# Scores kept with eight heads side by side in HBM, and the sum of the expert rows moved from POOL to VectorE

## The chip, the cores and the metric

The kernel runs on all 8 cores of one Trainium2 chip. Each core takes 2048 of the 16384 tokens, and no core talks to another. The time is the device time of the slowest core, in microseconds (us). A profile is one execution, recorded by the hardware on that core.

## The reference

One transformer layer on x of shape (2, 8192, 1024). The first half is attention over a window of 17 neighbouring keys, 16 heads of 64; the second half is a mixture of 8 experts, two for each token, with a shared expert.

```python
q = ln(silu(x @ Wq))                       # per head
k = ln(silu(x @ Wkv[:, :C])); v = silu(x @ Wkv[:, C:])
wp = silu(x @ Wwin + bwin)                 # width and sharpness of each head's window
scores[l, h, w] = sum_d q[l, h, d] * k_pad[l + w, h, d] / 8     # w = 0..16
attn = softmax(scores - (1 - sigmoid((width - |w - 8|) * sharp)) * 10000)
x = layernorm(x + silu((sum_w attn[..., w] * v_pad[l + w]) @ Wout))
# feed-forward: two experts of eight per token
out = sum_e rw[t, e] * (silu(x @ Wg[e]) * (x @ Wu[e])) @ Wd[e]
out = out + (silu(x @ Sg) * (x @ Su)) @ Sd
x = layernorm(x + out)
```

## The kernel before

All engines run programs written out by hand, which meet at semaphores. Nothing reorders them: each engine, and each queue of DMA issues (SP's and POOL's), takes its instructions in the order of the loops.

**Attention** runs in 27 steps s. The tokens lie in 19 tiles of 112 queries (the last has 32). In step s the projections for a later unit are made, the scores of tile s - 4, the softmax of tile s - 5 and the weighted values of tile s - 6. For a tile, TensorE (`scores`, L765) multiplies the queries with 128 keys for each of 16 heads, into two PSUM banks and in two halves w; ScalarE copies each half to SBUF (`scores_out`, L1655 and L1656), and SP stores it in a table `scdram` in HBM (L507), one row of 2048 numbers for each query. Query p needs the keys p to p + 16, a band along the diagonal. SP reads the band back (L531) with a row step of 2049 instead of 2048, so that each row starts one key later. It comes as 17 numbers for each of 16 heads. SP also loads the table `rkb` of key statistics (L493); it does so ahead of the band for three tiles in four, and behind it when i4 % 4 == 0.

VectorE does `softmax_a` (L1215 to L1227), ScalarE a tanh in place of the exponential (L1678), and VectorE `softmax_b` (L1234 to L1242), which leaves probabilities `prb` in bf16. SP scatters these along the diagonals of a zeroed table `awdram` (L518) and loads it as full rows (L543), which TensorE turns and multiplies with the values. POOL makes the penalty of the window in `pen` (`penalty_a`, `penalty_b`, L1862 to L1881) and starts casts of the experts' weights from HBM to HBM, a megabyte each (L1946).

**The feed-forward** has 39 tiles of 128 expert rows: gather (L2014), gate and up (L1004), then down, whose weighted rows are stored in `ydram` (L623).

**The last part** has 16 tiles m of 128 tokens. SP has loaded the tokens (L611). TensorE makes the shared expert's down product (L1090), VectorE adds it from PSUM (`shared_down_out`, L1552 and L1555). POOL gathers the two expert rows of each token from `ydram` (`gather_y`, L2038, two gathers of 512 KB, three tiles of buffers), adds them (L2055), and VectorE adds the result to the token with an accumulated row sum (`residual2`, L1562). ScalarE squares (L1803), VectorE finishes the variance (`variance2`, L1571 to L1574), POOL makes the reciprocal root (`rstd2`, L2004 to L2007), ScalarE normalizes (L1811), SP stores (L631). POOL's order in tile m is: gathers of tile m + 2, which wait for `residual2` of tile m - 1; the wait for the gathers of tile m; the sum; `rstd2` of tile m - 1.

Of the kernel before, what the change touches and what calls it, by code (L numbers as in the profile page):

```python
# [21 lines left out]
NH = 16  # L22
D = 64
K17 = 17
# [101 lines left out]
def build_program():  # L126
# [44 lines left out]
    with contextlib.ExitStack() as st:  # L171
# [13 lines left out]
        def sem(name):  # L185
# [189 lines left out]
        v_xg, v_h, v_y, v_sh, v_u2, v_var2 = (  # L375
            sem("v_xgT"), sem("v_h"), sem("v_y"), sem("v_shdown"), sem("v_resid2"),
            sem("v_var2"))
        g_ys, g_rs2 = sem("g_ysum"), sem("g_rstd2")

        a_P, a_S, a_wp, a_wps = (sem("a_proj"), sem("a_scores"), sem("a_wp"),  # L380
                                 sem("a_wpsilu"))
# [78 lines left out]
        def prog_sync(sp):  # L460
# [37 lines left out]
            for s in range(NS):  # L498
                i4, i5 = at_tile(s, 4), at_tile(s, 5)
                if i4 is not None:  # L500
                    n = nq(i4)
                    for w in range(2):

                        if i4 >= 3 and w == 0:
                            sp.wait_ge(m_g[(i4 - 3) % 2], 16 * ((i4 - 3) // 2 + 1))
                        sp.wait_ge(a_S, 2 * i4 + w + 1)
                        sp.dma_start(out=bass.AP(sc_dram[i4 % 3].tensor, 1024 * w,  # L507
                                                 [[2048, n], [1, 1024]]),
                                     in_=sw[w][0:n, :]).then_inc(m_sw[w], 16)
                if i5 is not None:  # L510

                    n = nq(i5)
                    if i5 == 0:
                        sp.wait_ge(m_zero, 48)
                    if i5 >= 3:
                        sp.wait_ge(m_wide[(i5 - 3) % 2], 16 * ((i5 - 3) // 2 + 1))
                    sp.wait_ge(v_sm, i5 + 1)
                    sp.dma_start(out=bass.AP(aw_dram[i5 % 3].tensor, 0,  # L518
                                             [[2049, n], [128, NH], [1, K17]]),
                                 in_=view(prb[i5 % 2], 0, [[K17, NH], [1, K17]], n)  # L520
                                 ).then_inc(m_sca, 16)
                if i4 is not None:
                    n = nq(i4)
                    if i4 >= 2:

                        sp.wait_ge(v_sm, i4 - 1)
                    if i4 % 4:
                        load_table(i4)
                    sp.wait_ge(m_sw[0], 16 * (i4 + 1))
                    sp.wait_ge(m_sw[1], 16 * (i4 + 1))  # L530
                    sp.dma_start(out=view(band[i4 % 2], 0, [[K17, NH], [1, K17]], n),  # L531
                                 in_=bass.AP(sc_dram[i4 % 3].tensor, 0,
                                             [[2049, n], [128, NH], [1, K17]])
                                 ).then_inc(m_g[i4 % 2], 16)
                if i4 is not None and i4 % 4 == 0:
                    sp.wait_ge(m_kt[(i4 // 4) % 2], 16 * (i4 // 8 + 1))
                    load_table(i4)
                if i5 is not None:
                    n = nq(i5)
                    sp.wait_ge(m_sca, 16 * (i5 + 1))  # L540
                    if i5 >= 2:
                        sp.wait_ge(p_at, 2 * (i5 - 2) + 2)
                    sp.dma_start(out=wide[i5 % 2][0:n, :],  # L543
                                 in_=bass.AP(aw_dram[i5 % 3].tensor, 0,
                                             [[2048, n], [1, 2048]])
                                 ).then_inc(m_wide[i5 % 2], 16)
                mt = turn_of(s)
                if mt is not None:
                    sp.wait_ge(v_x1, mt + 1)

                    sp.dma_start(out=bass.AP(x1_dram.tensor, 128 * mt * E,
                                             [[E, 128], [1, E]]),
                                 in_=xr[mt % 3][:]).then_inc(m_x1[mt % 3], 16)
                    sp.wait_ge(g_hi, mt + 1)
                    sp.dma_start(out=bass.AP(xb_dram.tensor, 128 * mt * E,
                                             [[E, 128], [1, E]]),
                                 in_=xhi[mt % 2][:]).then_inc(m_hi[mt % 2], 16)
                nxt = TOKTILE_AT.get(s - 6)
                if nxt is not None:
                    if nxt >= 3:  # L560
                        sp.wait_ge(v_lo, nxt - 2)
                    load_x(nxt)
                for place in range(5):
                    for k in fill_steps(s, place):
                        store_hidden(k)
                if s % 4 == 3 and s < 20:
                    u = s // 4
                    sp.wait_ge(g_kt, u + 1)
                    nj = 4 if u < 4 else 3
                    sp.dma_start(out=bass.AP(kt_dram[u].tensor, 0,  # L570
                                             [[32, 116], [116 * 32, nj], [1, 32]]),
                                 in_=view(kt[u % 2], 0, [[32, nj], [1, 32]], 116)
                                 ).then_inc(m_kt[u % 2], 16)
# [529 lines left out]
        def prog_vector(v):  # L1103
# [94 lines left out]
                              view(pV, 0, [[TQ, 4], [1, n]])).then_inc(v_av, 1)  # L1198

            def b3(t, n):  # L1200
                return view(t, 0, [[K17, NH], [1, K17]], n)

            def heads(t, base, n):

                return view(t, base, [[1, NH], [0, K17]], n)

            def softmax_a(i):
                n = nq(i)
# [3 lines left out]
                v.wait_ge(m_rk[i % 2], 16 * (i // 2 + 1))  # L1212
                if j == 0:
                    v.wait_ge(g_kt, u + 1)
                chain(v.tensor_tensor(L, L, view(rkb[i % 2], 0, [[1, NH], [32, K17]], n),  # L1215
                                      ALU.mult))
                chain(v.tensor_tensor(L, L, heads(rqs[u % 2], 16 * j, n), ALU.mult))
                if i in (0, NAT - 1):
                    z = 0 if i == 0 else 1
                    chain(v.tensor_tensor(  # L1220
                        b3(bden, n), heads(alq, 16 * z, n),
                        view(valid, K17 * z, [[0, NH], [1, K17]], n), ALU.mult))
                    chain(v.tensor_tensor(L, L, b3(bden, n), ALU.add))
                v.wait_ge(g_pen, i + 1)
                chain(v.tensor_tensor(L, L, b3(pen[i % 2], n), ALU.add))
                chain(v.reduce_max(smx[0:n, 0:16], L, AX.X))
                v.tensor_tensor(L, L, heads(smx, 0, n), ALU.subtract).then_inc(v_L, 1)  # L1227

            def softmax_b(i):
# [5 lines left out]
                chain(v.reciprocal(b3(bden, n), b3(bden, n)))  # L1235
                chain(v.scalar_tensor_tensor(L, L, 1.0, b3(bden, n),
                                             ALU.add, ALU.mult))
                chain(v.reduce_sum(smx[0:n, 16:32], L, AX.X))
                chain(v.reciprocal(smx[0:n, 32:48], smx[0:n, 16:32]))
                if i >= 2:  # L1240
                    v.wait_ge(m_sca, 16 * (i - 1))
                v.tensor_tensor(b3(prb[i % 2], n), L, heads(smx, 32, n),  # L1242
                                ALU.mult).then_inc(v_sm, 1)

            def unit_stats(u):
# [312 lines left out]
            def residual2(m):  # L1558
                X = xrow(m)
                v.wait_ge(v_sh, m + 1)  # L1560
                v.wait_ge(g_ys, m + 1)
                v.scalar_tensor_tensor(X, ybuf(m, 0), 1.0, X, ALU.bypass,  # L1562
                                       ALU.add, accum_out=ust2[:, m:m + 1]
                                       ).then_inc(v_u2, 1)

# [20 lines left out]
        def prog_scalar(a):  # L1586
# [63 lines left out]
            def scores_out(i, w):  # L1650
                n = nq(i)
                a.wait_ge(p_S, 4 * i + 2 * w + 2)
                if i:
                    a.wait_ge(m_sw[w], 16 * i)
                a.copy(sw[w][0:n, 0:512], pS[0][0:n, :])  # L1655
                a.copy(sw[w][0:n, 512:1024], pS[1][0:n, :]).then_inc(a_S, 1)  # L1656

            def window_out(i):
                n = nq(i)
# [161 lines left out]
        def prog_gpsimd(q):  # L1821
# [33 lines left out]

            def penalty_a(i):
                n = nq(i)
                P = view(pen[i % 2], 0, [[K17, NH], [1, K17]], n)
                sh = shp[i % 2]
                q.wait_ge(a_wps, i + 1)  # L1860

# [4 lines left out]
                                       4.75, 5.25, ALU.mult, ALU.add))  # L1866
                if i >= 2:
                    q.wait_ge(v_L, i - 1)
                gchain(q.tensor_tensor(P, view(sh, 0, [[1, NH], [0, K17]], n),
                                       view(rel, 0, [[K17, NH], [1, K17]], n),  # L1870
                                       ALU.subtract))
                q.tensor_tensor(P, P, view(sh, 16, [[1, NH], [0, K17]], n),
                                ALU.mult).then_inc(g_z, 1)

            def penalty_b(i):
                n = nq(i)
                P = view(pen[i % 2], 0, [[K17, NH], [1, K17]], n)
                q.wait_ge(a_pen, i + 1)
                gchain(q.tensor_scalar(P, P, 1.0, PEN / 2, ALU.subtract, ALU.mult))
                q.wait_ge(m_rk[i % 2], 16 * (i // 2 + 1))  # L1880
                q.tensor_tensor(P, P, view(rkb[i % 2], 16, [[1, NH], [32, K17]], n),  # L1881
                                ALU.add).then_inc(g_pen, 1)

            def high_part(m):
# [166 lines left out]
            for m in range(NTT):  # L2051
                if m + 2 < NTT:
                    gather_y(m + 2)
                q.wait_ge(m_yg[m % 3], 32 * (m // 3 + 1))
                q.tensor_tensor(ybuf(m, 0), ybuf(m, 0), ybuf(m, 1),  # L2055
                                ALU.add).then_inc(g_ys, 1)
                if m:
                    rstd2(m - 1)
            rstd2(NTT - 1)
# [115 lines left out]
```

## Time and profile before

| | |
|---|---|
| median of 3 runs | 1115.03 us (1114.31 to 1117.78) |
| the profiled execution | 1117.56 us |
| span of its slowest core, core 2 | 1115.7 us |
| the spans of the other cores | 1090.7 to 1113.0 us |
| busy: PE, DVE, ACT, POOL | 840.7, 461.1, 334.1, 295.8 us |
| granted TensorE clock, mean of core 2 | 0.883 of full speed |

The span goes from the first to the last instruction of core 2. PE is TensorE, DVE VectorE, ACT ScalarE, POOL GpSimd, and SPq the DMA issues of SyncE. A busy share is a mean over stages of different kinds, so the stretches are read one by one. "Landing" is the time from the issue of a DMA to its completion.

### The profile page before, as it was taken

How to read it: one execution, taken by the hardware profiler on the slowest of the kernel's cores; microseconds unless marked ns; L12 is line 12 of the kernel's file. 1: busy time of each engine (PE TensorE's matmuls, PEld its weight loads, DVE VectorE, ACT ScalarE, POOL GpSimd, SP SyncE). 2: the span in 40 equal slices, each digit the busy share in tenths (PEclk: the TensorE clock that was granted, in tenths of full speed). 3: DMA queues.
4: the chain of work that ended last, by engine and by line, in shares of the span. 5: the costliest groups of instructions: out<-in, count | busy, mean ns of one | idle time of the engine just before them, and what ended most of it. 6: DMA issues, size and time to landing. Idle time of an engine off the chain costs nothing.

```text
span 1115.7 us, 19153 instructions; the slowest of 8 cores (1090.7 to 1115.7 us)
## 1 busy us (share of the span) xinstructions
PE 840.7 (75%) x5706; PEld 449.3 (40%) x5783; DVE 461.1 (41%) x952; ACT 334.1 (30%) x602; POOL 295.8 (27%) x419
## 2 busy tenths in 40 slices
PE   1974877788788667753888998699999939975650
PEld 1542544455445445532444443355555413432210
DVE  1223434655465546553554536233233213423344
ACT  0231324244444433342321231022222213312333
POOL 3011212422222322233111001222222000058885
PEclk9987978789989798876998998899999979988885
DMA  9996886887699779869626137868866889778883
GB/s 164 164 162 128 114 143 95 150 164 167 119 168 168 146 154 144 172 134 207 149 70 176 58 95 292 286 139 140 140 139 213 186 290 323 298 248 261 263 284 132
DMA packets 122099, 196.44 MB, mean 176 GB/s; under 512 B 74996, under 2 KB 84852, under 8 KB 117300
## 3 DMA queue, kind: packets, MB, share of 16 engines
q1 hardware_dynamic: 103412, 123.91, 40.4%
q0 software_dynamic: 18592, 71.31, 35.2%
q8 instruction: 54, 0.88, 0.3%
q14 instruction: 41, 0.34, 0.1%
HBM read 174.14 MB, written 87.38 MB: 234 GB/s over the span
## 4 chain that ended last, share of the span: by engine, by line
PE 45%; DMA 22%; DVE 10%; issue 9%; POOL 8%; ACT 4%; SPq 1%; DVEq 1%; ACTq 0%; POOLq 0%
PE ps L1004 15%; DMA scdram<-sw 7%; PE ps L668 5%; PE ps L679 4%; PE ps L872 4%; PE ps L864 4%; DMA ydram<-yb 4%; PE ps L691 3%; DMA xg<-xbdram,toki 3%; DMA rkb<-ktdram 3%; POOL XT L2055 2%; DVE bden L1235 2%; DMA WK<-Wk 2%; DMA SU<-Su 2%; POOL sil L2005 2%
## 5 line engine op out<-in xcount | busy, mean ns | idle before, releaser
L1004 PE MATMUL ps<-wall,xgT 128*128 x605 | 138.5, 382 | 1.7 <-issue 0.7
L1090 PE MATMUL ps<-SD,hs 128*128 128x512 bf16 x251 | 71.0, 446 | 37.3 <-DVE xs L1555 19.7
L1004 PEld LDWEIGHTS ps<-wall,xgT 128*128 128x128 bf16 x624 | 59.9, 98 | 66.4 <-issue 3.1
L668 PE MATMUL ps<-XT,WQ 128*128 128x448 bf16 (+1 forms) x320 | 70.7, 373 | 16.9 <-DMA WK<-Wk 16.9
L668 PE MATMUL ps<-XT,WK 128*128 128x464 bf16 (+1 forms) x320 | 80.8, 407 | 0.0
L864 PE MATMUL ps<-XT,SG 128*128 128x512 bf16 x245 | 63.7, 404 | 22.3 <-DMA SU<-Su 16.1
L1004 PE MATMUL ps<-wall,XT 128*128 x258 | 63.5, 403 | 21.6 <-ACT yb L1796 13.9
L1527 DVE TENSOR_TENSOR hb<-sil,ps 128x512 bf16<-128x512 f32 x39 | 26.8, 688 | 115.1 <-ACT sil L1778 115.1
L679 PE MATMUL ps<-WV,XT 128*128 128x512 bf16 x286 | 72.3, 399 | 2.7 <-issue 1.6
L2014 POOL DMA_INDIRECT xg<-xbdram,toki x39 | 37.4, 960 | 136.4 <-PE ps L985 111.7
L789 PE MATMUL ps<-sb_ident,wide 112*128 112x112 bf16 (+1 forms) x304 | 25.1, 236 | 59.5 <-DVE att L1191 55.3
L1778 ACT ACTIVATE sil<-ps 128x512 f32<-128x512 f32 x39 | 23.3, 597 | 134.5 <-PE ps L1004 134.5
L872 PE MATMUL ps<-XT,SU 128*128 128x512 bf16 x252 | 62.6, 391 | 1.1 <-DVE lgall L1290 0.5
L1215 DVE TENSOR_TENSOR band<-band,rkb 112x272 f32<-112x272 f32 (+1 forms) x19 | 15.3, 806 | 108.6 <-DMA band<-scdram 57.7
L1090 PEld LDWEIGHTS ps<-SD,hs 128*128 128x128 bf16 x256 | 27.6, 111 | 80.6 <-issue 61.4
L1648 ACT ACTIVATE kr<-ps 128x464 bf16<-128x464 f32 (+1 forms) x40 | 21.0, 526 | 128.1 <-PE ps L668 128.1
L691 PE MATMUL ps<-WO,XT 128*128 128x512 bf16 x243 | 58.3, 379 | 0.7
L1940 POOL TENSOR_SCALAR ust<-ust 128x1 f32<-128x1 f32 x16 | 4.5, 281 | 202.7 <-DVE ust L1269 202.7
L1540 DVE TENSOR_SCALAR yb<-ps,probs 128x512 f32<-128x512 f32 x39 | 29.2, 750 | 68.0 <-DMA ydram<-yb 37.9
L1298 DVE TENSOR_TENSOR hsb<-sil,ps 128x512 bf16<-128x512 f32 x32 | 21.9, 685 | 73.8 <-PE ps L872 70.8
L1702 ACT ACTIVATE sil<-ps 128x512 f32<-128x512 f32 x32 | 19.1, 596 | 104.4 <-PE ps L864 101.6
L1004 PEld LDWEIGHTS ps<-wall,XT 128*128 128x128 bf16 x264 | 27.0, 102 | 57.7 <-issue 34.6
(246 smaller groups left out, 1571.1 us busy)
## 6 DMA issues: line engine op xcount, KB each, us to landing
ydram<-yb SPq DMA_DIRECT2D x39, 512.0 KB, 3.8
scdram<-sw SPq DMA_DIRECT2D x36, 448.0 KB, 11.7
wall<-wgbdram SPq DMA_DIRECT2D x7, 2048.0 KB
xr<-x SPq DMA_DIRECT2D x16, 512.0 KB, 10.2
x1dram<-xr SPq DMA_DIRECT2D x16, 512.0 KB, 7.0
wide<-awdram SPq DMA_DIRECT2D x18, 448.0 KB, 5.4
wgbdram<-Wg POOLq DMA_DIRECT2D x7, 1024.0 KB, 13.9
wgbdram<-Wu POOLq DMA_DIRECT2D x7, 1024.0 KB, 15.7
```

The costliest lines, as they stand in the source:

```text
L668: ins = pe.matmul(pP[use % 2][:, 0:w], W[:, 1024 * c + 128 * k:1024 * c + 128 * k + 128], xt(k, col, w), start=k == 0, stop=k == 7)
L679: ins = pe.matmul(pP[use % 2][:], xt(k, TQ * i, 128), WV[:, 1024 * k + 512 * gi:1024 * k + 512 * gi + 512], start=k == 0, stop=k == 7)
L691: ins = pe.matmul(pP[use % 2][:], xt(k, 128 * m, 128), WO[:, 1024 * k + 512 * gi:1024 * k + 512 * gi + 512], start=k == 0, stop=k == 7)
L789: ins = pe.transpose(pTb[:, TQ * t:TQ * t + n], wide[i % 2][0:n, 128 * p:128 * p + 128], ident[0:n, 0:n])
L864: ins = pe.matmul(g[:], SG[:, 1024 * f + 128 * c: 1024 * f + 128 * c + 128], xt(c, 512 * tb, 512), start=c == 0, stop=c == 7)
L872: ins = pe.matmul(u[:], SU[:, 1024 * f + 128 * c: 1024 * f + 128 * c + 128], xt(c, 512 * tb, 512), start=c == 0, stop=c == 7)
L1004: ins = pe.matmul(out, lhsT, w.bitcast(BF16), start=first, stop=last)
L1090: ins = pe.matmul(b[z][:], hs[:, TOK * c + 128 * m: TOK * c + 128 * m + 128], SD[:, 1024 * c + 512 * z: 1024 * c + 512 * z + 512], start=c ...
L1527: v.tensor_tensor(hb[t % 2][:], sil[t % 2][:], pairs[t % 2][1][:], ALU.mult).then_inc(v_h, 1)
L1540: v.tensor_scalar(yb[t % 3][:, 512:1024], pairs[(t + 2) % 3][1][:], probs[:, t:t + 1], None, ALU.mult).then_inc(v_y, 1)
L1778: a.activation(sil[t % 2][:], pairs[t % 2][0][:], AF.Silu).then_inc(a_gs, 1)
L2014: q.indirect_dma_start(out=xg[t % 3][:], out_offset=None, in_=xb_dram, in_offset=bass.IndirectOffsetOnAxis(ap=toki[:, t:t + 1], axis=0)).t ...
```

## The change

In `scdram` the eight heads of a half lie side by side for each key: number 8 * key + head, with the second half 1024 further on. The row step of the read is now 2056, so that each row still starts one key later, and a band row is 2 pieces of 136 numbers. ScalarE's copies write with a step of 8 numbers. The band, the penalty and everything of the softmax follow that order (half, key, head) in SBUF; the reductions over keys read with a step of 8, and the last operation of the softmax writes the probabilities head by head again (step 17), so that the scatter stays as it was. In the last part, the sum of the two expert rows leaves POOL: VectorE waits for the gathers itself and adds one row, then the other.

```diff
                     sp.wait_ge(m_sw[1], 16 * (i4 + 1))
-                    sp.dma_start(out=view(band[i4 % 2], 0, [[K17, NH], [1, K17]], n),
+
+                    sp.dma_start(out=view(band[i4 % 2], 0,
+                                          [[8 * K17, 2], [1, 8 * K17]], n),
                                  in_=bass.AP(sc_dram[i4 % 3].tensor, 0,
-                                             [[2049, n], [128, NH], [1, K17]])
+                                             [[2056, n], [1024, 2], [1, 8 * K17]])
                                  ).then_inc(m_g[i4 % 2], 16)
...
             def b3(t, n):
-                return view(t, 0, [[K17, NH], [1, K17]], n)
+                return view(t, 0, [[8 * K17, 2], [8, K17], [1, 8]], n)
+
+            def by_head(t, n):
+
+                return view(t, 0, [[8 * K17, 2], [1, 8], [8, K17]], n)
 
             def heads(t, base, n):
 
-                return view(t, base, [[1, NH], [0, K17]], n)
+                return view(t, base, [[8, 2], [0, K17], [1, 8]], n)
...
-                chain(v.tensor_tensor(L, L, view(rkb[i % 2], 0, [[1, NH], [32, K17]], n),
+                chain(v.tensor_tensor(L, L, view(rkb[i % 2], 0,
+                                                [[8, 2], [32, K17], [1, 8]], n),
                                       ALU.mult))
...
-                chain(v.reduce_max(smx[0:n, 0:16], L, AX.X))
+                chain(v.reduce_max(view(smx, 0, [[8, 2], [1, 8]], n),
+                                   by_head(band[i % 2], n), AX.X))
...
-                chain(v.reduce_sum(smx[0:n, 16:32], L, AX.X))
+                chain(v.reduce_sum(view(smx, 16, [[8, 2], [1, 8]], n),
+                                   by_head(band[i % 2], n), AX.X))
...
-                v.tensor_tensor(b3(prb[i % 2], n), L, heads(smx, 32, n),
+                v.tensor_tensor(view(prb[i % 2], 0, [[8 * K17, 2], [1, K17], [K17, 8]],
+                                     n), L, heads(smx, 32, n),
                                 ALU.mult).then_inc(v_sm, 1)
...
                 v.wait_ge(v_sh, m + 1)
-                v.wait_ge(g_ys, m + 1)
-                v.scalar_tensor_tensor(X, ybuf(m, 0), 1.0, X, ALU.bypass,
+                v.wait_ge(m_yg[m % 3], 32 * (m // 3 + 1))
+                chain(v.tensor_tensor(X, X, ybuf(m, 0), ALU.add))
+                v.scalar_tensor_tensor(X, ybuf(m, 1), 1.0, X, ALU.bypass,
                                        ALU.add, accum_out=ust2[:, m:m + 1]
                                        ).then_inc(v_u2, 1)
...
-                a.copy(sw[w][0:n, 0:512], pS[0][0:n, :])
-                a.copy(sw[w][0:n, 512:1024], pS[1][0:n, :]).then_inc(a_S, 1)
+
+                for h in range(2):
+                    ins = a.copy(view(sw[w], 4 * h, [[1, 4], [8, 128]], n),
+                                 view(pS[h], 0, [[128, 4], [1, 128]], n))
+                ins.then_inc(a_S, 1)
...
-                q.tensor_tensor(P, P, view(rkb[i % 2], 16, [[1, NH], [32, K17]], n),
+                q.tensor_tensor(P, P, view(rkb[i % 2], 16,
+                                           [[8, 2], [32, K17], [1, 8]], n),
                                 ALU.add).then_inc(g_pen, 1)
...
             for m in range(NTT):
                 if m + 2 < NTT:
                     gather_y(m + 2)
-                q.wait_ge(m_yg[m % 3], 32 * (m // 3 + 1))
-                q.tensor_tensor(ybuf(m, 0), ybuf(m, 0), ybuf(m, 1),
-                                ALU.add).then_inc(g_ys, 1)
                 if m:
                     rstd2(m - 1)
```

The order of POOL's instructions in the last part, from the first gather of a steady tile on, was this (v_resid2 and v_var2 are signals of VectorE, m_yg1 and m_yg2 the landings of gathers, g_chain POOL's own):

```order
L2038 DMA XT<-ydram,slots 128x1024 [waits v_resid2]
L2038 DMA XT<-ydram,slots 128x1024
L2055 TENSOR_TENSOR XT<-XT 128x1024 [waits m_yg1]
L2004 TENSOR_SCALAR sil0<-sil0 128x1 [waits v_var2]
L2005 TENSOR_TENSOR sil0<-sil0 128x1 [waits g_chain]
L2006 TENSOR_TENSOR sil0<-sil0 128x1 [waits g_chain]
L2007 TENSOR_SCALAR sil0<-sil0 128x1 [waits g_chain]
L2038 DMA XT<-ydram,slots 128x1024 [waits v_resid2]
```

And in the changed kernel, from the same place on:

```order
L2054 DMA XT<-ydram,slots 128x1024 [waits v_resid2]
L2054 DMA XT<-ydram,slots 128x1024
L2020 TENSOR_SCALAR sil0<-sil0 128x1 [waits v_var2]
L2021 TENSOR_TENSOR sil0<-sil0 128x1 [waits g_chain]
L2022 TENSOR_TENSOR sil0<-sil0 128x1 [waits g_chain]
L2023 TENSOR_SCALAR sil0<-sil0 128x1 [waits g_chain]
L2054 DMA XT<-ydram,slots 128x1024 [waits v_resid2]
```

The sum and its wait for the gathers are gone from POOL; nothing else there moved. VectorE's order before, for the tile with tokens in xs1 (ps0 and ps1 are PSUM banks, sil0 holds the sums of the rows):

```order
L1552 TENSOR_TENSOR xs1<-xs1,ps0 128x512 [waits p_shdown,m_xs1]
L1555 TENSOR_TENSOR xs1<-xs1,ps1 128x512
L1571 TENSOR_SCALAR sil0<-sil0 128x1 [waits v_resid2]
L1572 TENSOR_TENSOR sil0<-sil0 128x1 [waits v_chain]
L1574 SCALAR_TENSOR_TENSOR sil0<-sil0 128x1 [waits v_chain,a_sq2]
L1562 SCALAR_TENSOR_TENSOR xs1,sil0<-XT,xs1 128x1024 [waits v_shdown,g_ysum]
```

And in the changed kernel:

```order
L1563 TENSOR_TENSOR xs1<-xs1,ps0 128x512 [waits p_shdown,m_xs1]
L1566 TENSOR_TENSOR xs1<-xs1,ps1 128x512
L1583 TENSOR_SCALAR sil0<-sil0 128x1 [waits v_resid2]
L1584 TENSOR_TENSOR sil0<-sil0 128x1 [waits v_chain]
L1586 SCALAR_TENSOR_TENSOR sil0<-sil0 128x1 [waits v_chain,a_sq2]
L1573 TENSOR_TENSOR xs1<-xs1,XT 128x1024 [waits v_shdown,m_yg1]
L1574 SCALAR_TENSOR_TENSOR xs1,sil0<-XT,xs1 128x1024 [waits v_chain]
```

One addition of 1024 numbers stands ahead of the residual, and it is the one that waits for the gathers.

## Rows read from the trace of the kernel before

**Rows 1.** The page's chain that ended last, by line, share of the span

```profile
PE ps L1004 15%; DMA scdram<-sw 7%; PE ps L668 5%; PE ps L679 4%; PE ps L872 4%; PE ps L864 4%; DMA ydram<-yb 4%; PE ps L691 3%; DMA xg<-xbdram,toki 3%; DMA rkb<-ktdram 3%; POOL XT L2055 2%; DVE bden L1235 2%; DMA WK<-Wk 2%; DMA SU<-Su 2%; POOL sil L2005 2%
```

**Rows 2.** The chain in order of time, last part: start us, us, what

```profile
996.75 2.35 POOL XT L2055
...
1089.55 2.35 POOL XT L2055
...
1099.79 2.31 POOL XT L2055
```

**Rows 3.** Timeline of one tile: start, us, engine, line, [idle before <-releaser]

```profile
1014.72 0.23 POOL L2004 TENSOR_SCALAR sil<-sil 128x1 f32<-128x1 f32 x1
1014.74 1.24 DVE L1562 SCALAR_TENSOR_TENSOR XT<-XT 128x1024 f32<-128x1024 f32 x1 [4.61 <-POOL XT L2055]
1015.10 1.32 POOL L2005 TENSOR_TENSOR sil<-sil 128x1 f32<-128x1 f32 x1
...
1017.64 1.08 POOL L2038 DMA_INDIRECT XT<-ydram,slots  x1 [0.49 <-issue]
1017.69 0.16 DVE L1574 SCALAR_TENSOR_TENSOR sil<-sil 128x1 f32<-128x1 f32 x1 [0.17 <-DVE sil L1572]
...
1019.02 0.95 POOL L2038 DMA_INDIRECT XT<-ydram,slots  x1 [0.30 <-issue]
```

**Rows 4.** Windows: stretch, us, busy by engine, PEclk, DMA share, GB/s

```profile
940.00:960.00 20.00, 18.96 (x85) 8.25 (x85) 8.26 (x11) 7.56 (x11) 0.00 (x0) 1.00 0.88 333
1015.00:1030.00 15.00, 8.91 (x32) 3.43 (x32) 5.40 (x14) 4.69 (x6) 12.41 (x13) 0.89 0.88 267
...
1084.00:1086.00 2.00, 0.30 (x2) 0.00 (x0) 1.82 (x4) 0.42 (x1) 1.63 (x3) 1.00 1.03 422
```

**Rows 5.** Who waited for whom: us in total, times, longest us

```profile
DVE band L1215 <- DMA band<-scdram: 57.7, 10, 9.4
DVE band L1215 <- DMA rkb<-ktdram: 50.9, 5, 17.7
...
PE ps L765 <- ACT sw L1656: 29.6, 10, 5.7
```

**Rows 6.** The chain in order of time, attention

```profile
138.56 5.27 DMA band<-scdram
189.14 8.11 DMA rkb<-ktdram
```

**Rows 7.** Line L1284: duration ns min/median/max, forms

```profile
L1284 DVE TENSOR_TENSOR xlo<-xr,xhi x16: 1224/1226/1416, 212.6 to 657.8; 128x1024 bf16<-128x1024 f32 x16
```

**Rows 8.** Timeline of the end, VectorE and POOL

```profile
1094.37 2.33 POOL L2055 TENSOR_TENSOR yb<-yb 128x1024 f32<-128x1024 f32 x1
1094.61 2.11 DVE L1572 TENSOR_TENSOR sil<-sil 128x1 f32<-128x1 f32 x1
...
1105.51 0.57 POOL L2005 TENSOR_TENSOR sil<-sil 128x1 f32<-128x1 f32 x1
```

**Rows 9.** Line L2038, the gathers of expert rows

```profile
DMA to landing us min/median/max: 4.3/6.4/8.7
```

**Rows 10.** Line L531, then 556 to 564 us: its queue and the last band

```profile
DMA to landing us min/median/max: 3.1/4.8/9.3
...
q1 hardware_dynamic: 2449, 0.43, 39.1%
...
band<-scdram SPq DMA_DIRECT2D x1, 34.0 KB, 3.6
```

**Rows 11.** Single lines: duration ns min/median/max; and groups by form: mean

```profile
L1215 DVE TENSOR_TENSOR band<-band,rkb x19: 612/634/1366, 100.9 to 573.0; 112x272 f32<-112x272 f32 x18, 32x272 f32<-32x272 f32 x1
L1217 DVE TENSOR_TENSOR band<-band,rqs x19: 431/443/952, 102.4 to 573.7; 112x272 f32<-112x272 f32 x18, 32x272 f32<-32x272 f32 x1
L1610 ACT ACTIVATE rqs<-vst x5: 287/315/315, 70.2 to 486.9; 112x64 f32<-112x64 f32 x4, 112x48 f32<-112x48 f32 x1
L1602 ACT ACTIVATE vst<-vst x5: 242/256/257, 69.7 to 486.3; 112x64 f32<-112x64 f32 x4, 112x48 f32<-112x48 f32 x1
```

More of the change, by code:

```diff
@@ L377, in build_program @@
             sem("v_var2"))
-        g_ys, g_rs2 = sem("g_ysum"), sem("g_rstd2")
+        g_rs2 = sem("g_rstd2")
         a_P, a_S, a_wp, a_wps = (sem("a_proj"), sem("a_scores"), sem("a_wp"),
@@ L1221, in softmax_a @@
                         b3(bden, n), heads(alq, 16 * z, n),
-                        view(valid, K17 * z, [[0, NH], [1, K17]], n), ALU.mult))
+                        view(valid, K17 * z, [[0, 2], [1, K17], [0, 8]], n),
+                        ALU.mult))
                     chain(v.tensor_tensor(L, L, b3(bden, n), ALU.add))
@@ L1857, in penalty_a @@
                 n = nq(i)
-                P = view(pen[i % 2], 0, [[K17, NH], [1, K17]], n)
+                P = view(pen[i % 2], 0, [[8 * K17, 2], [8, K17], [1, 8]], n)
                 sh = shp[i % 2]
@@ L1868, in penalty_a @@
                     q.wait_ge(v_L, i - 1)
-                gchain(q.tensor_tensor(P, view(sh, 0, [[1, NH], [0, K17]], n),
-                                       view(rel, 0, [[K17, NH], [1, K17]], n),
+                gchain(q.tensor_tensor(P, view(sh, 0, [[8, 2], [0, K17], [1, 8]], n),
+                                       view(rel, 0, [[0, 2], [1, K17], [0, 8]], n),
                                        ALU.subtract))
-                q.tensor_tensor(P, P, view(sh, 16, [[1, NH], [0, K17]], n),
+                q.tensor_tensor(P, P, view(sh, 16, [[8, 2], [0, K17], [1, 8]], n),
                                 ALU.mult).then_inc(g_z, 1)
@@ L1876, in penalty_b @@
                 n = nq(i)
-                P = view(pen[i % 2], 0, [[K17, NH], [1, K17]], n)
+                P = view(pen[i % 2], 0, [[8 * K17, 2], [8, K17], [1, 8]], n)
                 q.wait_ge(a_pen, i + 1)
```

## The prediction

> **What bounds the kernel now.** I read the chain of waits first. Over the whole span it is led by matmuls (L1004, L668, L679, L864, L872), but two things in it belong to this change: the store of the scores, 7% of the span, and the sum on POOL, L2055, 2% [rows 1]. So two stretches matter, and the feed-forward between them (about 600 to 976 us), whose instructions are unchanged, should only shift.
>
> The last stretch comes next, because its rows are the clearest. The chain of waits has the sum on POOL once in each tile, from 996.75 to 1089.55 (13 such rows, two shown): 12 periods in 92.8 us, 7.73 us each [rows 2]. The timeline of one period [rows 3] shows a loop that is POOL's alone. After L2055 come the small operations of the second rstd (L2004 to L2007, from 1014.72 on) and 0.49 us of idle, 2.92 us together to 1017.64; two gathers (L2038, to 1019.97, 2.33 us); and the next sum (2.35 us). With 0.11 us of gaps these make 7.71, from L2004 to L2004. VectorE starts only when the sum is there: 4.61 us of idle ended by it. The DMA queues carry 267 GB/s there, at a share of 0.88 [rows 4].
>
> In the attention stretch (to about 600 us) I read the waits. VectorE stood 57.7 us (10 times) for the gathered band and 50.9 us (5 times) for the table rkb, which is issued right behind a gather in every fourth tile; TensorE stood 29.6 us for ScalarE's copy of the scores [rows 5]. Not all of it counts: the chain crosses the gather or the table in 7 of 19 tiles, for 4.94 (table), 5.27, 8.11 (table), 4.79, 8.26 (table), 5.10 and 7.79 us (table), in order of time, of which the second and third are shown [rows 6]. Between them it runs through matmuls, ScalarE's copies and softmax.
>
> **The last part.** Removed from POOL: 16 sums of 2.35 us and their wait for the gather. Added to VectorE: 16 additions of 1024 f32 from two SBUF operands. The nearest row is L1284, two SBUF operands of the same length, 1.226 us [rows 7]; with 0.1 us for the chain wait, 1.33 us.
>
> VectorE's work per tile was 3.1 us (1014.74 to 1017.85, L1562 to L1574) and becomes 4.45 us. What queues behind the new wait for the gather on VectorE are L1562, the next tile's L1552 and L1555 and so TensorE's banks; all of them waited for the sum before, so nothing new is exposed. POOL's period is 7.71 - 2.35 - 0.1 = 5.26 us. So VectorE does not become the bound, and if POOL did, 5.3 us would be the period.
>
> Two things hold it above that. One is data: a tile moves two gathers, a load and a store of 512 KB each, 2.10 MB. The best stretch of 20 us with all kinds of traffic, 940 to 960, moved 333 GB/s at a share of 0.88 [rows 4]: 6.3 us a tile. The other is that POOL and VectorE hold each other up. The row L1572, a one-column operation of 0.16 us elsewhere, took 2.11 us while L2055 ran on POOL, and POOL's L2005 took 1.32 us beside L1562 against 0.57 us with nothing long beside it [rows 3, 8]. With the new addition VectorE does 2.5 us of such work per tile instead of 1.24, and the rstd operations, or a gather's read of its row numbers, can each be held for up to 1.2 us: POOL's period then comes to 5.3 + 1.2 = 6.5 us. It is 4.5 us (5.26 - 0.75) if nothing meets.
>
> TensorE was busy for 8.91 us with 32 matmuls in 1015 to 1030 us, 4.5 us a tile, at a granted clock of 0.89 of full speed [rows 4], so between its two levels. It may be two tiles ahead, and so it hides in 6.3 us. I take 6.3 us, the traffic's figure; the ends are 5.3 (POOL alone) and 7.2 (traffic at 290 GB/s, or two hold-ups). Twelve periods: 12 x (7.73 - 6.3) = 17 us. At the end, the old chain has sums 13, 14 and 15 behind the last gather (1089.55 to the end of the last L2055 at 1102.1, 12.5 us) [rows 2]; now it has the landing of the last gather, 6.4 us after issue by the median [rows 9], and 1.33 us: 12.5 - 7.7 = 4.8, and 1.1 us (2.35 + 0.1 - 1.33) are saved on the first tile: 6 us. Last part: -23 us, with ends -12 (12 x 0.53 + 6) and -35 (12 x 2.4 + 6).
>
> The Trainium skill ("SBUF — State Buffer", section on the two separate sides) says that a VectorE operation with two SBUF inputs and a GpSimd operation that reads SBUF exclude each other for the whole instruction. The trace agrees (2.11 us against 0.16). It speaks against moving the sum, since both of VectorE's long operations then exclude POOL; by it the period would be the 6.5 us above, by data 6.3.
>
> **The scores, what is removed.** The gather of the band had 16 pieces of 17 f32 for each of 112 rows, 1792 pieces of 68 bytes; now 2 pieces of 136 f32, 224 of 544 bytes. The last tile, 32 rows and 512 pieces, landed in 3.6 us [rows 10], all of them in 4.8 us at the median, 3.1 at least and 9.3 at most [rows 10]. So a gather saves about 1.5 us (1.2 to 1.8); where the table waits behind it, up to 3.2 us (three crossings of about 8.1, against 4.9 for the first of this kind). Three crossings at 2.5 us and four at 1.5 us: -14 us, ends 7 x 1.2 = -8 and, at 3.2 and 2.5 us, -20. Fewer pieces also free the queues. In 556 to 564 us, 2449 packets, nearly all small, took 39.1% of 16 engines' 8 us, 20 ns each [rows 10]; 1568 fewer save 2.0 us of every DMA engine per tile. That helps the store of the scores, which is on the chain in the same tiles, but it waits mostly for megabyte casts. I take -4 us, ends 0 and -14.
>
> **The scores, what is added.** ScalarE's four copies per tile (L1655, L1656) now write f32 at steps of 32 bytes; the two reductions on VectorE read at such steps; the probabilities are written at steps of 34 bytes. What a step costs, one pair of rows shows for reads: L1215, which reads rkb at steps of 128 bytes, takes 0.634 us, L1217 0.443 us, the same operation without it [rows 11]: +0.19 us for 272 elements, 0.70 ns each. L1215 loses that now, as it reads 8 in a row. So VectorE pays -0.19 + 2 x 0.19 = +0.19 us a tile, +0.38 if the write of probabilities pays too. No row has a plain copy that writes in steps. Bounds: nothing; or 1.0 ns an element by the small L1610, which writes at 16 bytes and takes 0.315 us, against L1602's 0.256 (but another function) [rows 11], which is +0.5 us a copy. I take +0.2 us. Two of the four are on the path in a typical tile (the first pair holds TensorE's second half of the scores, the second pair holds the store): +0.4 us a tile, so 19 x (0.28 + 0.4) = +13 us, ends +3 and +28. POOL's penalty operations change shape too; L1881 waits 86 us in all for rkb anyway and hides it.
>
> The Trainium skill ("SBUF — State Buffer", section on Door 1, the DMA port swizzle, in its note on cachelines) says that lines have 16 bytes and that each access which goes to a new line pays, so that 4 f32 are the farthest free step. L1215 agrees for reads. By it, a step of 32 bytes pays like one of 128, and ScalarE's writes would pay as well: +0.36 us a copy at L1215's price.
>
> Attention: -14 - 4 + 13 = -5 us, ends -30 and +20 (the crossings that shrink let TensorE's work be late next, and the costs lie in series with both).
>
> **Sum.** Against the profiled execution, 1117.56 us (span 1115.7 and 1.9 around it): -23 - 5 = -28, 1089.5 us. The median of the runs, 1115.03, is 2.5 us below it: 1087 us.
>
> **Rivals.**
> 1. *The stepped accesses eat the gain in attention.* For it: TensorE already stands 29.6 us for that copy, so each added ns there shows. Against: ScalarE is busy only 30% of the span. With +0.5 us a copy, two of them on the path, and 0.38 on VectorE: 19 x 1.4 = +27, -18 as before, so +9, and the last part -23: -14, 1101 us.
> 2. *The last part runs at POOL's own pace, and the queues profit.* For it: the window from 1084 to 1086 us carried 422 GB/s [rows 4]. Against: no stretch of 20 us reaches 340. 12 x 2.4 + 6 = -35, attention -14 (the direct part, nothing added): -49, 1066 us.
> 3. *Hold-ups keep POOL near its old period.* VectorE's 2.5 us fall on the rstd operations and on the gathers: 7.2 us a period, last part 12 x 0.53 + 6 = -12, attention -5: -17, 1098 us.
> 4. *Slower.* ScalarE's copies write one f32 to a line and pay double. 4 x 0.585 us, nearly all of it in series with the scores matmuls, plus 0.38 us of VectorE, makes 2.7 us a tile, 19 x 2.7 = +52; less 18 and 23 that is +11: 1126 us. It decides from 2.2 us a tile upwards (41 / 19). Nothing shows such a price; L1610 speaks for less.
> 5. *The gather isn't what the wait is for.* Where it lands late it queues behind casts, and fewer pieces change nothing: attention +13, last part -23: 1105 us.
>
> **Chances.** Forecast 0.45 (its own range 1074 to 1098), rival 1 0.13, rival 2 0.17, rival 3 0.10, rival 4 0.05, rival 5 0.10. A difference of 0.3% (3.3 us) is about what can be told from none. Slower by more: rival 4, 0.05; within it 0.03, from the ends of rivals 1 and 5; faster 0.92. Range for 8 in 10: 1063 to 1106 us, which takes in rivals 1, 2, 3 and 5 and leaves out rival 4 and the tails.
>
> **What the profile after would show.** Right: periods of the last part of 6 to 6.5 us at over 310 GB/s, VectorE's new addition at 1.23 us, VectorE idle for the gather and no more for POOL; the gather of the band landing in about 3 us; its share in VectorE's 57.7 us down by a third. Wrong: a period near 5.3 (then data is no limit) or above 7 (hold-ups, to be seen as POOL operations of one column over 1 us); copies of scores at 0.58 us (no price for steps) or above 1 us (rival 4); start of the feed-forward later than before. What would break the sum most is ScalarE's price for a stepped write, for which I have only a small neighbour.

## The result, and the profile after

The changed kernel took 1111.06 us at the median of 20 runs (1107.57 to 1117.88), the kernel before 1117.73 us at the median of 20 runs taken with them. The ratio is 0.9954, with a 95% interval of 0.9935 to 0.9973: 0.46% faster, some 5 us. Two of the 20 runs of the kernel before (1176 and 1178 us) were slow ones, of a kind that the changed kernel's 20 do not have; the ratio leaves them out. Forecast were 28 us.

The two profiled executions are nearer to each other than that: 1117.56 us before and 1117.88 us after, which is the longest of the changed kernel's 20 runs. Its slowest core is core 3, with a span of 1116.3 us; before it was core 2 with 1115.7 us. The mean of the eight spans went from 1103.8 to 1102.6 us. Over the 20 runs of the changed kernel that mean lies between 1099.3 and 1105.2 us, with a median of 1101.0, so the profiled one is unusual in its slowest core and 1.6 us above the middle in the mean. What follows compares these two executions, so it explains why the change is worth close to nothing, and not the last few us of the ratio. Cores of one kernel differ too, so where one core before would be set against another core after, means over all eight stand beside it.

The first view is a table of times at which a stage begins, each as the mean over the eight cores, read from the first and last instructions of a line on each core.

| stage begins or ends | before, us | after, us | difference, us |
|---|---|---|---|
| first softmax (L1215; after L1221) | 99.9 | 99.5 | -0.4 |
| first output projection (L691; L693) | 186.5 | 189.7 | +3.3 |
| first matmul of the shared expert (L864; L866) | 517.4 | 531.7 | +14.3 |
| first matmul of gate and up (L1004; L1006) | 703.3 | 721.5 | +18.2 |
| last matmul of down (same lines) | 963.9 | 984.5 | +20.6 |
| last part begins on POOL (L2048; L2064) | 969.0 | 989.7 | +20.7 |
| end of the span | 1103.8 | 1102.6 | -1.2 |
| length of the last part | 134.8 | 112.9 | -21.9 |

So two large effects stand against each other. The last part is 22 us shorter, as forecast (23). Everything ahead of it became 21 us longer, where 5 us less were forecast. The last part's length is alike on all cores: 134.1 to 136.6 us before, 112.0 to 114.7 after.

The busy times of the page after, core 3, say where to look. The share of POOL fell from 27% to 24%; VectorE and ScalarE rose by 36 and 31 us:

```profile
PE 849.4 (76%) x5783; PEld 450.9 (40%) x5783; DVE 497.1 (45%) x968; ACT 365.5 (33%) x602; POOL 263.0 (24%) x403
...
DMA packets 93427, 196.44 MB, mean 176 GB/s; under 512 B 42228, under 2 KB 56180, under 8 KB 88628
...
PE ps L1006 12%; DMA xg<-xbdram,toki 6%; PE ps L681 5%; PE ps L670 5%; DMA ydram<-yb 5%; PE ps L866 4%; PE ps L693 4%; PE ps L874 4%; DMA scdram<-sw 4%; DMA yb<-ydram,slots 3%; DVE bden L1244 2%; ACT sw L1669 2%; DMA rkb<-ktdram 2%; DMA XT<-ydram,slots 2%; DMA SU<-Su 2%
```

Of VectorE's 36 us, 19.6 are the 16 new additions (1.226 us each). There are 28,672 packets fewer. Against [rows 1], the sum on POOL is gone from the chain, and the store of the scores fell from 7% to 4% of it. ScalarE's copy of the scores is new among the lines listed, with 2%.

### The last part after

These are rows of the timeline of the changed kernel, core 3 (start us, duration us, engine and line, in brackets the idle time before and what ended it):

```profile
1025.33 1.23 DVE L1573 TENSOR_TENSOR XT<-XT 128x1024 f32<-128x1024 f32 x1
1025.47 2.04 POOL L2054 DMA_INDIRECT yb<-ydram,slots  x1 [0.48 <-issue]
1026.66 1.23 DVE L1574 SCALAR_TENSOR_TENSOR XT<-XT 128x1024 f32<-128x1024 f32 x1
1027.78 0.94 POOL L2054 DMA_INDIRECT yb<-ydram,slots  x1 [0.27 <-issue]
...
1029.80 1.23 DVE L1573 TENSOR_TENSOR XT<-XT 128x1024 f32<-128x1024 f32 x1
1029.89 1.19 POOL L2022 TENSOR_TENSOR sil<-sil 128x1 f32<-128x1 f32 x1
1031.13 1.23 DVE L1574 SCALAR_TENSOR_TENSOR XT<-XT 128x1024 f32<-128x1024 f32 x1
1031.24 1.21 POOL L2023 TENSOR_SCALAR sil<-sil 128x1 f32<-128x1 f32 x1 [0.16 <-POOL sil L2022]
...
1038.80 1.23 DVE L1573 TENSOR_TENSOR XT<-XT,yb 128x1024 f32<-128x1024 f32 x1 [3.72 <-DMA yb<-ydram,slots]
```

VectorE no longer waits for POOL as it did in [rows 3], but for the gather itself. Both of its long operations can hold POOL up: a gather's issue that starts inside one takes 2.04 us instead of the 0.95 and 1.08 of [rows 3], and operations on one column take 1.19 and 1.21 us, where 0.18 and 0.24 us are their times with nothing long beside them. The next rows answer to [rows 4] and [rows 9]: first windows of the last part (us busy of PE, PEld, DVE, ACT, POOL, then the granted clock, the DMA share and GB/s), then the waits of VectorE's new addition and the landing of the gathers.

```profile
1015.00:1030.00 15.00, 13.13 (x52) 5.41 (x53) 13.13 (x29) 6.41 (x10) 11.57 (x17) 0.89 0.71 217
1030.00:1045.00 15.00, 8.76 (x36) 3.44 (x34) 8.27 (x17) 5.86 (x7) 11.84 (x16) 0.83 0.97 308
1045.00:1060.00 15.00, 10.93 (x39) 4.14 (x38) 8.81 (x17) 4.63 (x6) 11.73 (x17) 0.84 0.99 326
1060.00:1075.00 15.00, 8.43 (x37) 3.33 (x35) 10.62 (x22) 5.60 (x8) 10.10 (x14) 0.99 0.96 313
1075.00:1090.00 15.00, 7.23 (x32) 2.98 (x32) 8.47 (x20) 5.80 (x9) 10.32 (x14) 1.00 0.99 339
...
  DMA XT<-ydram,slots: 21.8, 8
  DMA yb<-ydram,slots: 9.7, 4
...
DMA to landing us min/median/max: 4.3/9.8/15.0
```

From 1030 us on the DMA share is 0.96 to 0.99 and the rate 308 to 339 GB/s; before, five windows from 1015 to 1090 us had 0.81 to 0.89 and 257 to 283 GB/s. A gather lands after 9.8 us instead of 6.4 at the median. In 1015 to 1030 us, though, the share is only 0.71. The chain shows two stretches. These are its longest pieces from 1015 us on:

```profile
1044.35 14.44 DMA yb<-ydram,slots
1063.68 14.51 DMA yb<-ydram,slots
1089.18 12.21 DMA XT<-ydram,slots
```

Up to the gather at 1044.35 us the chain of a steady tile runs through POOL's own instructions: five periods from the gather at 1015.14 us to that at 1043.01, 5.57 us each. From there on it runs through the landing of the gathers: seven periods to 1087.84 us, 6.40 us each. So POOL is the pace in the first five, and the transfers are the bound in the seven behind them.

### The attention stretch after

Single lines, the first three of the kernel before, the others of the changed one (duration in ns as min/median/max, start of the first and the last, forms):

```profile
L1655 ACT COPY sw<-ps x38: 566/585/587, 72.2 to 551.4; 112x512 f32<-112x512 f32 x36, 32x512 f32<-32x512 f32 x2
L1242 DVE TENSOR_TENSOR prb<-band,smx x19: 430/441/443, 110.3 to 585.0; 112x272 bf16<-112x272 f32 x18, 32x272 bf16<-32x272 f32 x1
L1238 DVE TENSOR_REDUCE smx<-band x19: 424/435/438, 109.4 to 584.1; 112x16 f32<-112x272 f32 x18, 32x16 f32<-32x272 f32 x1
...
L1669 ACT COPY sw<-ps x76: 1062/1116/1152, 70.1 to 561.5; 112x512 f32<-112x512 f32 x72, 32x512 f32<-32x512 f32 x4
L1252 DVE TENSOR_TENSOR prb<-band,smx x19: 1279/1297/1319, 107.3 to 597.0; 112x272 bf16<-112x272 f32 x18, 32x272 bf16<-32x272 f32 x1
L1247 DVE TENSOR_REDUCE smx<-band x19: 623/640/647, 106.2 to 595.8; 112x16 f32<-112x272 f32 x18, 32x16 f32<-32x272 f32 x1
L1221 DVE TENSOR_TENSOR band<-band,rkb x19: 423/433/1034, 97.8 to 584.8; 112x272 f32<-112x272 f32 x18, 32x272 f32<-32x272 f32 x1
```

Before, the copy took 585 ns at the median, the write of the probabilities 441 and the reduction 435, and L1221's forerunner L1215 took 634 [rows 11]. So the copy that writes f32 numbers 32 bytes apart costs 0.53 us more for 512 numbers (1.04 ns each). The operation that writes bf16 numbers 34 bytes apart costs 0.86 us more for 272 (3.1 ns each). The reductions that read f32 32 bytes apart cost 0.20 us more each (0.75 ns), and the product with rkb, which lost its step, costs 0.20 us less. VectorE does 1.06 us more per tile. On ScalarE the two copies of a pair overlap a little: a pair takes 2.02 us (L1669 x2) instead of 1.07 (254.05 to 255.12 us, L1655 and L1656), so its two pairs make 1.9 us more per tile.

The waits in 73 to 600 us answer to [rows 5] (us in total, times, longest):

```profile
DVE band L1221 <- DMA rkb<-ktdram: 42.1, 5, 16.0
PE ps L767 <- ACT sw L1669: 38.7, 17, 6.5
```

and the waits for the gather of the band, from the line of L532, with its landing:

```profile
  DVE band L1221: 8.9, 4
...
DMA to landing us min/median/max: 2.1/4.9/7.3
```

VectorE's wait for the band fell from 57.7 us to 8.9, and over the eight cores from 49.6 us on average to 12.4. The median landing of the gather is 4.9 us here and 4.8 in [rows 10], but these are two different cores. On each core by itself it fell, by 0.3 to 2.0 us (core 2 from 4.8 to 4.5, core 3 from 5.3 to 4.9, core 0 from 5.6 to 3.6); the mean of the eight medians went from 5.2 to 4.1 us. Over cores 0, 2, 3 and 5, in 60 to 520 us, TensorE's wait for the copy of the scores rose from 29.8 us (mean of 26.8, 29.6, 31.2 and 31.7) to 43.3 us (43.7, 42.7, 42.1 and 44.8). Its wait for VectorE's copy of the turned probabilities, the largest one before, did not fall (42.0 and 42.7 us).

In order of time, the chain of the changed kernel crosses these transfers in attention:

```profile
83.03 10.87 DMA scdram<-sw
94.39 3.24 DMA rkb<-ktdram
283.27 12.18 DMA scdram<-sw
295.94 7.86 DMA rkb<-ktdram
396.14 10.51 DMA scdram<-sw
407.13 5.14 DMA rkb<-ktdram
501.58 7.49 DMA scdram<-sw
509.56 5.46 DMA rkb<-ktdram
```

The band is in none of the long pieces now, and the table in four, 21.7 us in all. Before, band and table together made 44.3 us in seven crossings [rows 6]. The store of the scores went from 14.5% to 7.6% of the chain in 60 to 600 us (78 to 41 us). These are two different cores again. Over all eight, store, table and band together made 87.0 us of the chain on average before and 32.9 after (core 3 is the exception, with 49.8 and 62.7), while ScalarE's copies of the scores went from 7.6 to 20.9 us. The transfers gave up some 54 us of the chain, and yet the stretch is longer: what took their place is compute. The next section measures it on one tile.

### One tile of attention, piece by piece

Two tiles can be compared in which no transfer stands in the chain, one of each kernel. Chain of the kernel before, core 2, in order of time (start us, us, what):

```profile
231.11 1.86 DVE bden L1235
...
236.00 0.91 PE ps L789 x8
...
253.51 0.36 PE ps L765 x8
253.87 1.63 PE ps L668 x8
...
255.65 0.55 ACT sq L1648
...
257.07 1.86 DVE bden L1235
```

Chain of the changed kernel, core 3:

```profile
221.54 1.86 DVE bden L1244
...
227.40 0.91 PE ps L791 x8
...
244.97 0.41 PE ps L767 x8
...
245.50 1.49 ACT sw L1669 x2
...
247.31 0.60 ACT sq L1660
...
248.78 1.86 DVE bden L1244
```

From one reciprocal to the next it took 25.96 us before and 27.24 us after, 1.28 us more. From the reciprocal to TensorE's turn of the probabilities it is 4.89 and 5.86 us: 0.97 us more, which is the reduction (0.20) and the write of the probabilities (0.86), less 0.09 by which the copy behind them was shorter. From the scores' matmuls to the reciprocal it is 3.56 and 3.81 us: 0.25 us more. There the kernel before goes through the projection's eight matmuls (L668, 1.63 us), the changed one through ScalarE's copies (1.49 us of 2.02). The copies had lain beside the projection and came out just behind it. The rest, 0.06 us, is spread.

Over more tiles: from the reciprocal of tile 4 to that of tile 16, core 2 took 309.3 us before and 321.4 after, core 3 307.0 and 329.3. Per tile that is 25.8 and 25.6 us before, 26.8 and 27.4 after, 1.0 and 1.9 us more. Over all eight cores it is 1.06 us more on average (0.1 on core 0 to 1.9 on core 3), net of all that the transfers gave back.

### The profile page after: what moved, and what is told of

Its sections match the earlier page's. It is cut to its first block, busy times and chain, and to the rows that moved or that the text cites. A ratio compares the mean times of both kernels' runs of the same rounds, so it can differ in the third digit from the quotient of the medians.

```text
span 1116.3 us, 19230 instructions; the slowest of 8 cores (1089.5 to 1116.3 us)
## 1 busy us (share of the span) xinstructions
PE 849.4 (76%) x5783; PEld 450.9 (40%) x5783; DVE 497.1 (45%) x968; ACT 365.5 (33%) x602; POOL 263.0 (24%) x403
## 4 chain that ended last, share of the span: by engine, by line
PE 45%; DMA 23%; DVE 11%; issue 8%; ACT 5%; POOL 3%; SPq 1%; DVEq 1%; ACTq 0%; POOLq 0%
PE ps L1006 12%; DMA xg<-xbdram,toki 6%; PE ps L681 5%; PE ps L670 5%; DMA ydram<-yb 5%; PE ps L866 4%; PE ps L693 4%; PE ps L874 4%; DMA scdram<-sw 4%; DMA yb<-ydram,slots 3%; DVE bden L1244 2%; ACT sw L1669 2%; DMA rkb<-ktdram 2%; DMA XT<-ydram,slots 2%; DMA SU<-Su 2%
## 5 line engine op out<-in xcount | busy, mean ns | idle before, releaser
L1006 PE MATMUL ps<-wall,xgT 128*128 x624 | 142.9, 383 | 0.8 <-issue 0.4
L1006 PEld LDWEIGHTS ps<-wall,xgT 128*128 128x128 bf16 x624 | 60.1, 98 | 67.4 <-issue 4.4
L1092 PE MATMUL ps<-SD,hs 128*128 128x512 bf16 x256 | 62.4, 404 | 26.1 <-DVE xs L1566 17.3
L681 PE MATMUL ps<-WV,XT 128*128 128x512 bf16 x304 | 81.6, 419 | 0.0
L866 PE MATMUL ps<-XT,SG 128*128 128x512 bf16 x256 | 67.2, 410 | 18.7 <-DMA SU<-Su 13.9
L1669 ACT COPY sw<-ps 112x512 f32<-112x512 f32 (+1 forms) x76 | 76.5, 1113 | 14.9 <-PE ps L767 8.3
L1006 PE MATMUL ps<-wall,XT 128*128 x264 | 63.4, 399 | 21.5 <-DVE yb L1551 19.9
L1538 DVE TENSOR_TENSOR hb<-sil,ps 128x512 bf16<-128x512 f32 x39 | 26.8, 688 | 118.8 <-ACT sil L1793 118.8
L693 PE MATMUL ps<-WO,XT 128*128 128x512 bf16 x256 | 60.2, 379 | 0.0
L1660 ACT ACTIVATE vr<-ps 128x512 bf16<-128x512 f32 x38 | 22.7, 597 | 98.8 <-PE ps L681 98.8
L1717 ACT ACTIVATE sil<-ps 128x512 f32<-128x512 f32 x32 | 19.2, 599 | 102.8 <-PE ps L866 99.9
L767 PE MATMUL ps<-kr,qr 64*112 64x128 bf16 (+1 forms) x304 | 18.0, 242 | 44.7 <-ACT sw L1669 44.7
```

Of the source, the lines that this page charges most:

```text
L681: ins = pe.matmul(pP[use % 2][:], xt(k, TQ * i, 128), WV[:, 1024 * k + 512 * gi:1024 * k + 512 * gi + 512], start=k == 0, stop=k == 7)
L693: ins = pe.matmul(pP[use % 2][:], xt(k, 128 * m, 128), WO[:, 1024 * k + 512 * gi:1024 * k + 512 * gi + 512], start=k == 0, stop=k == 7)
L866: ins = pe.matmul(g[:], SG[:, 1024 * f + 128 * c: 1024 * f + 128 * c + 128], xt(c, 512 * tb, 512), start=c == 0, stop=c == 7)
L1006: ins = pe.matmul(out, lhsT, w.bitcast(BF16), start=first, stop=last)
L1092: ins = pe.matmul(b[z][:], hs[:, TOK * c + 128 * m: TOK * c + 128 * m + 128], SD[:, 1024 * c + 512 * z: 1024 * c + 512 * z + 512], start=c ...
L1538: v.tensor_tensor(hb[t % 2][:], sil[t % 2][:], pairs[t % 2][1][:], ALU.mult).then_inc(v_h, 1)
```

## The experiments

None was run. What is said of causes above and below is therefore read from two traces and not tested by undoing one part at a time. The two edits do lie in separate stretches of the program, so the traces can be read for each by itself; that the two do not act on each other is assumed and not shown. Four variants would have told apart what is open; none was tried.

1. The last part's sum on VectorE alone, with the scores as before. If the two parts add up, this should be some 20 us faster than the kernel before, as an estimate from the table. If the last part got shorter only because the cores came to it at other times, it is less.
2. The scores' layout alone. It should be some 17 to 21 us slower (the 20.7 us of the table, or the 22 us of the last part less the 5 us that the ratio gives).
3. The probabilities written in a row, with the band read in steps of 8 instead. The result is the same. As an estimate from the rows, the operation should then take about the reduction's 0.64 us instead of 1.30:

```diff
-                v.tensor_tensor(view(prb[i % 2], 0, [[8 * K17, 2], [1, K17], [K17, 8]],
-                                     n), L, heads(smx, 32, n),
+                v.tensor_tensor(view(prb[i % 2], 0, [[K17, NH], [1, K17]], n),
+                                by_head(band[i % 2], n),
+                                view(smx, 32, [[8, 2], [1, 8], [0, K17]], n),
                                 ALU.mult).then_inc(v_sm, 1)
```

4. ScalarE's copies key by key, so that they write runs of 4 numbers and the steps are on the side of PSUM. No row of either kernel has such a read, so its price is not known:

```diff
-                    ins = a.copy(view(sw[w], 4 * h, [[1, 4], [8, 128]], n),
-                                 view(pS[h], 0, [[128, 4], [1, 128]], n))
+                    ins = a.copy(view(sw[w], 4 * h, [[8, 128], [1, 4]], n),
+                                 view(pS[h], 0, [[1, 128], [128, 4]], n))
```

## Why the prediction was wrong

The forecast was 1087 us in a range of 1063 to 1106. The median is 1111, outside. The direction held, the size did not: 5 us instead of 28.

**The last part: right in its size, and in its bound for seven periods of twelve; the term for the end came to nothing.** Twelve periods at 6.3 us were forecast, 17 us less than before. From the first gather of the first steady tile to that of the last it is now 1015.14 to 1087.84 us, 6.06 us a tile, against 92.66 us and 7.72 before (994.53 to 1087.19): 20 us less. The forecast took the rate of the best 20 us, 333 GB/s; the four windows from 1030 us on have 308 to 339, and the seven periods there take 6.40 us. The five before them take 5.57 us, near the 5.3 us of rival 2 (POOL's own pace), which the forecast did not have in its own case; the mean of 6.06 is a mixture of the two. As an account of the whole last part, rival 2 and rival 3 (7.2 us) are out. TensorE kept up, with 7 to 13 us busy in 15.

The 6 us for the two ends did not come. The start gave 0.6 us: from L2048 to the first steady gather it took 14.15 us, and 13.54 from L2064 on. The end gave nothing: from the first gather of the last pair it was 28.5 us before (1087.19 to 1115.7) and is 28.5 us after (1087.84 to 1116.3). The step that failed there is the landing of the last gather, taken at the old median of 6.4 us. With the queues full it is 12.2 us in the chain (1089.18 to 1101.39), or 11.4 us from the end of its issue at 1090.12 to VectorE's last addition at 1101.49. The two errors nearly cancel: 20.6 us by these two cores, 21.9 by the mean of all, 23 forecast.

POOL and VectorE hold each other up somewhat more than before. POOL's four one-column operations of the rstd are busy for 37.7 us over the 16 tiles, where it was 30.8. The hold-up also moved: before, it fell on L2005 (1.32 us at the median, as in [rows 3]), while L2007 took 0.23; now their successors L2021 and L2023 take 0.57 and 1.13. This agrees with the rule of the Trainium skill ("SBUF — State Buffer", section on the two separate sides), that a VectorE operation with two SBUF inputs and a GpSimd operation that reads SBUF exclude each other. What it cost is not settled. The period from 1025.47 to 1032.62 us, which is on POOL's pace, took 7.15 us with three such hold-ups, some 3 us by the rows above; from 1043 us on, the chain is in the transfers.

**Attention: the step that failed is "The scores, what is added".** Two of its prices were wrong.

- ScalarE's copy was taken at +0.2 us, between bounds of 0 and +0.5. It costs +0.53 us by itself and +0.48 as half of a pair, which is the upper bound, the one that came from the small L1610 [rows 11]. No row stood behind the value taken. The prediction's estimate by the note on lines of 16 bytes in the Trainium skill ("SBUF — State Buffer", section on Door 1, the DMA port swizzle) was +0.36, which is nearer to the measured price than the value taken.
- The write of the probabilities was counted like a read of the same kind, +0.19 us, and only by half: the sum used 0.28 us for all of VectorE. It costs +0.86 us. The mistake was to carry a price per number from reads of 4 bytes to writes of 2 bytes. VectorE's upper end was 0.38 us, where 1.06 us was measured. Whether the direction, the element size or the step of 34 bytes makes this access so dear is not separated here.
- The reductions were right (+0.19 us each forecast, +0.20 measured), and so was the product with rkb (-0.19, -0.20).

The note on lines of 16 bytes in the Trainium skill ("SBUF — State Buffer", section on Door 1, the DMA port swizzle) gave the direction in each case: all three accesses with steps beyond 16 bytes got slower, and the one that lost its step got faster. The sizes are the traces': 0.75 ns a number for a read, 1.04 for ScalarE's write of f32, 3.1 for VectorE's write of bf16.

Put into the forecast's own sum, with its two copies of four on the path, the measured prices make 19 x (1.06 + 0.95) = +38 us; less the 18 us taken for the faster gather, +20. Measured are +18.2 us at the first matmul of gate and up and +20.7 at the start of the last part. That agreement is no proof of the parts, and one tile speaks against them. The tile taken apart above has 0.97 us of VectorE and only 0.25 of ScalarE's on the path. By that tile, 19 x 1.28 = +24 us, which leaves about 6 us for the faster gather, and not 18. So either too much was counted for the copies and too much for the gather, and the two errors cancel, or this tile is not typical; the mean over 12 tiles and eight cores, +1.06 us net, fits both.

**Attention: what the gather gave.** The freed queues came, but smaller than forecast. In 60 to 600 us SP's queue, which carries the band and the scores (q1 of the page), took 46.4% of the 16 engines before and 41.4% after, as means over the eight cores. That is 27 us of all engines, where 19 tiles of 2.0 us, 38 us, were forecast, and a few us of it come from the slower pace, by which less was moved in that time. The landing was forecast to fall from 4.8 to about 3 us. It fell from 5.2 to 4.1 us as the mean of the cores' medians, 1.1 us instead of 1.5 (1.2 to 1.8), so the saving that was argued from the tile of 32 rows had the right direction and was somewhat too large. VectorE's wait for the band fell by more than that explains, from 49.6 to 12.4 us. It arrives at the band later, and the store of the scores ahead of the gather lands sooner (7.8 us instead of 10.2, mean of the cores' medians). How much of it is the one and how much the other stays open. What the sum missed is where that saving goes. A tile whose chain runs through the transfers has a second way beside it, through softmax and ScalarE's copies, that is nearly as long, and that second way grew by the prices above. So the wait became compute. This is read from the chains (54 us less of transfers, and a longer stretch) and was not tested.

**The rivals.** Rival 1 (the stepped accesses eat the gain, 1101 us at +0.5 us a copy) is the mechanism that the traces point to, with a price on VectorE that it lacked. Two signs that the prediction named as wrong came with it: copies of the scores above 1 us, and a later start of the feed-forward. Rival 4, a copy that pays double, was given 0.05 for its price. The copy does nearly pay double (1.116 against 0.585 us), but not in series: its 2.7 us a tile would have been 52 us, and 1.06 us a tile came on average. What decides is how much of the copies lies behind the projection's matmuls, and that was readable before. The chain through L668 (1.63 us) and L1648, beside a pair of copies of 1.07 us, shows a slack of about half a us.

**What stays open.** How the 21 us divide between ScalarE's copies and the probabilities, and how much the faster gather gave back; whether the new layout would be a gain by itself without these two prices; why the stretch of gate, up and down is 2.4 us longer, though its instructions are the same; why the transfers became the bound of the last part only after five periods; and whether the last part alone would keep its full 22 us. That the last part alone would be faster than both kernels is likely by these numbers and was not tried.

## What to carry to other kernels

A layout that makes a transfer's pieces larger moves the steps into the engines' accesses. Price each of these by its direction, its element size and its engine, and do not take one row of reads for all. When a write and a read can exchange the step by another loop order in the same instruction, look at the price of both: here a stepped f32 read cost 0.20 us and a stepped bf16 write 0.86 us for the same 272 numbers. And when a stretch becomes bound by transfers, the latency measured when the queues had slack no longer holds for its last one.

## What the runs showed of the hardware that was not expected

- VectorE's write of 272 bf16 numbers 34 bytes apart took 1.30 us against 0.44 us in a row, three times as long. ScalarE's write of 512 f32 numbers 32 bytes apart took 1.12 us against 0.585.
- A gather of a band in 224 pieces of 544 bytes landed in 4.1 us and one in 1792 pieces of 68 bytes in 5.2 us (mean of the eight cores' medians) in this mix of traffic: an eighth of the pieces saved a fifth of the time.
- A POOL gather's issue was held up too while VectorE did a long operation with two SBUF inputs: 2.04 and 1.80 us against 0.95.
- POOL's product of the penalty with runs of 8 numbers instead of 17 (L1887, before L1872) took 0.767 us at the median against 0.648, and its sum with rkb (L1896, before L1881), which lost its step of 128 bytes, 0.759 against 0.895.
